# All pairs of the first half mixed by quarters of the PE array

## The chip, the cores and the metric

The kernel runs on one core of one Trainium2 chip. The metric is device time in microseconds (us). Five engines run their own instruction streams and meet by semaphores: TensorE (PE in the profile, with its weight loads as PEld), VectorE (DVE), ScalarE (ACT), GpSimd (POOL) and SyncE (SP, which here issues nearly all transfers).

## The reference, cut to what matters

The input x is a batch of 32 samples of 64 tokens by 1024 features in float32. Two blocks follow each other, each with a residual:

```python
def reference(...):
    # block 1: c is the 64 x 64 condition matrix picked by the sample's index
    y = einsum('bct,bcd->bdt', x, cond_weights[itok])      # mixes the 64 tokens of a sample
    x = x + ffn(y)            # silu(y @ w1 + b1) * (y @ w2 + b2), then @ w3 + b3
    # block 2: a linear layer with a LoRA picked by the index, then a mixture of LoRA experts
    z = x @ W + (x @ A[itok]) @ B[itok]
    x = x + z @ W_org + sum_e coeff[b, e] * (z @ down[e]) @ up[e]
    return x
```

The change lies in the first line, the mixing of the 64 tokens of each sample.

## The kernel before

The batch is worked in two halves (h = 0, 1) of 16 samples, which are 8 pairs of samples (c = 0 to 7; PAIRS is 8). Each half goes through six stages (up0, up1, down, lin, exp, expup). A stage is a two by two block product done with seven products (Strassen's scheme in Winograd's form), which are numbered n = 0, 1, 2, ... through the whole kernel. Each product is four or six groups of four chunks, and each chunk is three 128 by 128 by 512 matmuls (lines 715 to 717), since float32 operands are split into a high and a low part: ACT rounds the high part (s_hi for activations, t_hi for weights), and DVE subtracts it to get the low part (s_lo, t_lo).

A pair of samples is one tile of 128 partitions (two samples of 64 tokens) by 1024 features. Its mixing matrix, `mix[:, c, :]`, is 128 by 128 with the two 64 by 64 condition matrices on its diagonal and zeros elsewhere. There are two ways to mix a pair. In the full way (line 818) each of the 8 column blocks of 128 features is one matmul of the whole array against the whole matrix, zeros included. By quarters (line 827, `mix_quarters`) each column block is four matmuls of 64 by 64, one for each quarter of the array, against the two condition matrices only. A float32 matmul stands as two records in the trace, so a pair has 16 records in the full way and 64 by quarters. Either way the results fill two PSUM banks, and ACT copies them into r (`copy_mixed`, line 990); only the order in which it reads and writes differs.

At the start of the program the order is this.

- SP issues the transfers without waiting for anything: the condition matrices, pairs 1 to 3, the first half of weight block 11 (line 599), pairs 4 and 5, the second half of block 11, pairs 6 and 7, then weight blocks 21, 12 and 22 (line 547). ACT issues pair 0. The queue serves them in turn.
- PE runs five warm-up matmuls (line 872), mixes pairs 0 to 5 (`mixing`), does groups 0 and 1 of product 0, mixes pairs 6 and 7 (`mixing_between`), does groups 2 and 3, and goes on with products 1, 2, 3. Each pair waits for its matrix, for its transfer and, from pair 4 on, for the copies that free its banks.
- ACT copies pairs 0 to 2, rounds the first half of block 11 (line 957), copies pair 3, rounds the activations of product 0 in four pieces (line 1000) and the second half of block 11, copies pairs 4 and 5, rounds the activations of product 1 (line 925) and then block 21 for product 1 (line 957).
- DVE subtracts behind ACT in the same order (line 1047), then makes sums of weight blocks (line 1159: T1 from blocks 12 and 11, T2 from block 22 and T1, each in two parts, in the order T1, T2, T1, T2), then S1 and S2, sums of activations (lines 1093 and 1097). S2 is the activation operand of product 2 and T2 its weight operand. Both are split by ACT and DVE in turn before product 2 can start.
- POOL copies the condition matrices of the first half into mix, waits until all 8 pairs are mixed (`mixed_full`), and then copies those of the second half (line 517).

For h = 1 every pair is mixed by quarters. For h = 0 pairs 5, 6 and 7 are, and pairs 0 to 4 are mixed in the full way.

Of the kernel before, what the change touches and what calls it, by code (L numbers as in the profile page):

```python
# [238 lines left out]

def by_quarters(h, c):
    return h > 0 or c >= 5

def dve_scales(n):
# [49 lines left out]
def build(nc, x_pairs, x_t, idx, cond_t, b_upgate, b_down, lora_a, lora_b, keys_t, wq_t,  # L295
# [3 lines left out]
    with ExitStack() as ctx:  # L299
# [407 lines left out]
        def tensor_engine(pe):  # L707
# [98 lines left out]
            def mixing():  # L806

                for c in range(PAIRS - len(MIX_LATE)):
                    bank = mix_bank(0, c)
                    wait_mixing(0, c)  # L810
                    if c >= 4:
                        pe.wait_ge(mixed_copied, c - 1)
                    if by_quarters(0, c):
                        mix_quarters(0, c, bank)
                        continue
                    out = banks[:, bank:bank + 2, :].rearrange("p a (k m) -> p (a k) m", m=P)
                    for k in range(K):
                        last = pe.matmul(out[:, k, :], x_pair(0, c)[:, k * P:(k + 1) * P], mix[:, c, :], start=True, stop=True)  # L818
                    last.then_inc(mixed_full, 1)
# [93 lines left out]
        def scalar_engine(act):  # L913
# [66 lines left out]
            def copy_mixed(h, c):  # L980
                t, bank = c // (PAIRS // 2), mix_bank(h, c)
                act.wait_ge(mixed_full, h * PAIRS + c + 1)
                base = first_block(h, True) + 2 * t
                dst = r[:, base:base + 2, :].rearrange("p a (k n) -> p (a k) n", n=TN)
                dst, src = dst[:, :, c % 4 * P:(c % 4 + 1) * P], banks[:, bank:bank + 2, :]
                if not by_quarters(h, c):
                    src = src.rearrange("p a (k m) -> p (a k) m", m=P)
                else:
                    dst, src = dst.rearrange("p k (j m) -> p j k m", m=S), src.rearrange("p j (k m) -> p j k m", m=S)
                act.copy(dst, src).then_inc(mixed_copied, 1)  # L990
# [440 lines left out]
```

## Time and profile before

| what | value |
|---|---|
| time, median of 3 runs | 974.87 us (974.63 to 975.2) |
| span of the profiled execution | 972.9 us |
| PE busy | 967.4 us, 99% |
| DVE busy | 799.9 us, 82% |
| ACT busy | 406.2 us, 42% |
| mean DMA rate over the span | 87 GB/s |
| DMA rate in the first 24 us once it runs | about 410 GB/s |

The profiled execution has a span but no timed figure of its own. The median of the timed runs is 1.97 us above the span, which is taken for what lies around it. Times in rows are counted from the start of the span. A busy PE is not always an advancing PE: matmuls overlap in the records, so the chain of waits, which counts each only until the next begins, is the better view of how long a group of matmuls holds the engine up.

### The profile page before, as it was taken

What the parts mean: (1) busy time and instruction counts of PE and PEld (TensorE: products, weight loads), DVE (VectorE), ACT (ScalarE), POOL (GpSimd) and SP (SyncE); (2) the same over time, 40 slices, a digit from 0 to 9 for tenths busy, and PEclk for the clock granted to TensorE, in tenths of its full rate; (3) what the DMA queues carried; (4) which work ended last, traced back from release to release, by engine and by line L of the source; (5) the groups of instructions that cost most, each with busy time, mean ns of one, the idle gap of its engine ahead of it and who ended that gap; (6) DMA issues with size and microseconds to landing.
All of it is one profiled execution on the core that took longest, in us unless ns stands there. A gap on an engine that the chain in (4) does not pass through costs nothing.

```text
span 972.9 us, 13604 instructions
## 1 busy us (share of the span) xinstructions
PE 967.4 (99%) x5318; PEld 798.8 (82%) x5318; DVE 799.9 (82%) x647; ACT 406.2 (42%) x376; POOL 33.8 (3%) x63
## 2 busy tenths in 40 slices
PE   9999999999999999999999999999999999999998
PEld 8788888888888888888888888888888888888886
DVE  4977877998867897778787888789987879886987
ACT  6643553443345433332356444543333543323221
POOL 2500000000000000000110000000000000000001
PEclk9999999999999999999999999999999999999999
DMA  9032044025012102240541211521340131022013
GB/s 356 3 116 80 1 166 180 19 75 187 24 44 105 69 1 65 76 185 0 196 153 44 87 44 46 213 87 31 119 154 1 44 130 44 1 74 79 0 44 130
DMA packets 23342, 84.49 MB, mean 87 GB/s; under 512 B 2722, under 2 KB 6834, under 8 KB 17522
## 3 DMA queue, kind: packets, MB, share of 16 engines
q1 hardware_dynamic: 21024, 75.77, 21.4%
q0 software_dynamic: 2112, 7.36, 2.1%
q8 instruction: 43, 0.70, 0.3%
q10 hardware_dynamic: 146, 0.52, 0.2%
q14 instruction: 17, 0.14, 0.0%
HBM read 75.25 MB, written 8.39 MB: 86 GB/s over the span
## 4 chain that ended last, share of the span: by engine, by line
PE 99%; DVE 0%; issue 0%
PE banks L715 32%; PE banks L717 31%; PE banks L716 31%; PE banks L777 1%; PE banks L827 1%; PE banks L818 1%; PE banks L796 1%; PE banks L872 0%; PE banks L851 0%; PE banks L867 0%; DVE r L1180 0%; DVE r L1049 0%; PE banks L861 0%; PE banks L857 0%
## 5 line engine op out<-in xcount | busy, mean ns | idle before, releaser
L715 PE MATMUL banks<-s_hi,t_hi 128*128 128x512 f32 x1344 | 525.8, 391 | 0.7 <-issue 0.7
L716 PE MATMUL banks<-s_lo,t_hi 128*128 128x512 f32 x1344 | 523.2, 389 | 0.0
L717 PE MATMUL banks<-s_hi,t_lo 128*128 128x512 f32 x1344 | 523.0, 389 | 0.0
L715 PEld LDWEIGHTS banks<-s_hi,t_hi 128*128 128x128 f32 x1344 | 252.2, 188 | 55.2 <-issue 2.2
L717 PEld LDWEIGHTS banks<-s_hi,t_lo 128*128 128x128 f32 x1344 | 252.3, 188 | 53.0
L716 PEld LDWEIGHTS banks<-s_lo,t_hi 128*128 128x128 f32 x1344 | 252.3, 188 | 51.7
L1047 DVE TENSOR_TENSOR t_lo<-w,t_hi 128x1024 fp32r<-128x1024 f32 x134 | 160.0, 1218 | 12.1 <-ACT t_hi L957 12.1
L1175 DVE TENSOR_TENSOR r<-banks,r 128x1024 f32<-128x1024 f32 x102 | 123.5, 1220 | 44.2 <-PE banks L717 41.0
L957 ACT CAST t_hi<-w 128x1024 fp32r<-128x1024 f32 x134 | 136.6, 1048 | 50.2 <-PE banks L717 42.2
L925 ACT CAST s_hi<-st 128x2048 fp32r<-128x2048 f32 x40 | 76.6, 1914 | 177.0 <-PE banks L717 121.6
L1047 DVE TENSOR_TENSOR s_lo<-st,s_hi 128x2048 fp32r<-128x2048 f32 x40 | 91.6, 2290 | 44.9 <-ACT s_hi L925 44.9
L925 ACT CAST s_hi<-r 128x2048 fp32r<-128x2048 f32 (+1 forms) x35 | 61.7, 1767 | 155.0 <-PE banks L717 155.0
L1047 DVE TENSOR_TENSOR s_lo<-r,s_hi 128x2048 fp32r<-128x2048 f32 (+2 forms) x39 | 76.3, 1962 | 21.9 <-ACT s_hi L925 21.4
L957 ACT CAST t_hi<-we 128x1024 fp32r<-128x1024 f32 x34 | 35.3, 1053 | 71.6 <-PE banks L717 64.6
L1159 DVE TENSOR_TENSOR w<-w 128x1024 f32<-128x1024 f32 x50 | 59.8, 1219 | 0.0
L969 ACT COPY r<-banks 128x1024 f32<-128x1024 f32 x40 | 40.3, 1008 | 15.9 <-PE banks L717 10.0
L1047 DVE TENSOR_TENSOR t_lo<-we,t_hi 128x1024 fp32r<-128x1024 f32 x34 | 41.0, 1221 | 0.3
L1200 DVE TENSOR_TENSOR r<-banks,r 128x1024 f32<-128x1024 f32 x14 | 17.0, 1223 | 23.9 <-PE banks L717 23.9
L925 ACT CAST s_hi<-we 128x1024 fp32r<-128x1024 f32 x8 | 8.4, 1050 | 43.0 <-DVE we L1097 19.2
L1190 DVE SCALAR_TENSOR_TENSOR r<-banks,b_dn_sb,r 128x512 f32<-128x512 f32 x32 | 22.3, 745 | 4.6 <-PE banks L717 4.6
L1097 DVE TENSOR_TENSOR st<-st,r 128x2048 f32<-128x2048 f32 x10 | 22.9, 2295 | 1.0
L1159 DVE TENSOR_TENSOR we<-w 128x1024 f32<-128x1024 f32 x18 | 22.1, 1226 | 1.9 <-issue 0.5
(89 smaller groups left out, 402.4 us busy)
## 6 DMA issues: line engine op xcount, KB each, us to landing
w<-w_up_in SPq DMA_DIRECT2D x15, 1024.0 KB, 5.2
w<-w_base_in SPq DMA_DIRECT2D x10, 1024.0 KB, 4.8
w<-w_down_in SPq DMA_DIRECT2D x8, 1024.0 KB, 5.5
r<-x_t_in SPq DMA_DIRECT2D x8, 1024.0 KB, 6.8
w<-w_lin_in SPq DMA_DIRECT2D x8, 1024.0 KB, 5.1
out_t<-r POOLq DMA_DIRECT2D x14, 512.0 KB, 3.6
st<-x_pairs_in SPq DMA_DIRECT2D x11, 512.0 KB, 5.8
we<-w_expin_in SPq DMA_DIRECT2D x10, 512.0 KB, 4.5
```

The lines of the kernel that those rows point to most:

```text
L715: pe.matmul(out, w_hi, x_hi, start=start, stop=False, skip_group_check=True)
L716: pe.matmul(out, w_hi, x_lo, start=False, stop=False, skip_group_check=True)
L717: return pe.matmul(out, w_lo, x_hi, start=False, stop=stop, skip_group_check=True)
L925: act.copy(s_hi[:, slot, cols], s_source(n)).then_inc(s_hi_done, 1)
L957: act.copy(t_hi[:, T_ID[n, j] % 4, :], t_source(n, j)).then_inc(t_hi_done, 1)
L969: act.copy(half_block(n, at), half_banks(n, at)).then_inc(snapped, 1)
L1047: return dve.tensor_tensor(out, value, hi.bitcast(F32), ALU.subtract)
L1097: dve.tensor_tensor(upper, lower, a[0], ALU.subtract).then_inc(s_made, 1)
L1159: dve.tensor_tensor(out, left, right, ALU.subtract).then_inc(t_made, 1)
L1175: dve.tensor_tensor(half_block(n, at), half_banks(n, at), half_block(n, at), ALU.add).then_inc(summed, 1)
L1190: dve.scalar_tensor_tensor(out=group_block(n, at), in0=banks[:, bank_of(n, at), :], scalar=b_dn_sb[:, m:m + 1], in1=group_block(n, at), op ...
L1200: dve.tensor_tensor(e_block(to), half_banks(n, 2), e_block(base), ALU.add).then_inc(summed, 1)
```

## The change

```diff
@@ -239,7 +239,7 @@
 def by_quarters(h, c):
-    return h > 0 or c >= 5
+    return True
```

`by_quarters` is asked at two places: by PE's `mixing` for pairs 0 to 5 of the first half, and by ACT's `copy_mixed`, which must read the banks in the order in which they were written. With the change pairs 0 to 4 of the first half take the quarters too: 5 times 8 full matmuls go, and 5 times 32 matmuls of 64 by 64 come. Waits, order of instructions, banks and transfers stay as they are.

## Rows read from the trace of the kernel before

**Rows 1.** Page, chain that ended last: share of the span by engine

```profile
PE 99%; DVE 0%; issue 0%
```

**Rows 2.** Waits of PE, whole span: waiter, releaser, us in total, times, longest

```profile
PE banks L872 <- DVE r L1049: 1.4, 1, 1.4
PE banks L715 <- issue: 0.7, 1, 0.7
```

**Rows 3.** Chain of work in order of time, first 30 us: start, us, what

```profile
1.45 4.53 PE banks L872 x10
5.98 9.15 PE banks L818 x80
15.13 1.09 PE banks L827 x64
16.22 0.43 PE banks L715
...
21.90 2.04 PE banks L827 x128
```

**Rows 4.** Chain of work, 25 to 60 us, around the start of product 2

```profile
40.49 0.66 issue
41.15 0.47 PE banks L715
41.61 0.23 PE banks L716
```

**Rows 5.** Timeline of DVE, 20 to 65 us: start, us, instruction, [idle before <-releaser]

```profile
21.29 2.29 DVE L1047 TENSOR_TENSOR s_lo<-r,s_hi 128x2048 fp32r<-128x2048 f32 x1 [2.33 <-ACT s_hi L925]
23.50 2.35 DVE L1047 TENSOR_TENSOR t_lo<-w,t_hi 128x1024 fp32r<-128x1024 f32 x2
25.77 1.26 DVE L1159 TENSOR_TENSOR w<-w 128x1024 f32<-128x1024 f32 x1
27.13 1.25 DVE L1159 TENSOR_TENSOR we<-w 128x1024 f32<-128x1024 f32 x1
...
37.58 2.29 DVE L1047 TENSOR_TENSOR s_lo<-st,s_hi 128x2048 fp32r<-128x2048 f32 x1 [2.03 <-ACT s_hi L925]
39.79 2.43 DVE L1047 TENSOR_TENSOR t_lo<-we,t_hi 128x1024 fp32r<-128x1024 f32 x2
```

**Rows 6.** Timeline, all engines, first 40 us: the rows of ACT

```profile
12.50 1.05 ACT L957 CAST t_hi<-w 128x1024 fp32r<-128x1024 f32 x1
...
14.50 2.18 ACT L1000 CAST s_hi<-r 128x512 fp32r<-128x512 f32 x4
...
19.34 1.91 ACT L925 CAST s_hi<-r 128x2048 fp32r<-128x2048 f32 x1
...
21.62 1.99 ACT L957 CAST t_hi<-w 128x1024 fp32r<-128x1024 f32 x2 [0.37 <-DMA w<-w_up_in]
```

**Rows 7.** The same timeline: SP's issues (start, us to issue, transfer, count)

```profile
3.25 0.48 SPq L599 DMA_DIRECT2D w<-w_up_in  x1
3.78 0.91 SPq L568 DMA_DIRECT2D r<-x_pairs_in  x2
...
6.21 1.38 SPq L547 DMA_DIRECT2D w<-w_up_in  x3
```

**Rows 8.** DMA issues at 3.3, 4.4, 6.4, 7.4 us: KB, us from issue to landing

```profile
w<-w_up_in SPq DMA_DIRECT2D x1, 512.0 KB, 7.7
...
r<-x_pairs_in SPq DMA_DIRECT2D x1, 512.0 KB, 9.3
...
w<-w_up_in SPq DMA_DIRECT2D x1, 1024.0 KB, 15.4
...
w<-w_up_in SPq DMA_DIRECT2D x1, 1024.0 KB, 19.4
```

**Rows 9.** Line 990, first 60 us: ns min/median/max, first and last start

```profile
L990 ACT COPY r<-banks x8: 1005/1013/1023, 8.0 to 25.3; 128x1024 f32<-128x1024 f32 x8
```

**Rows 10.** POOL: line 517 in the first 60 us, its timeline 23 to 45 us

```profile
L517 POOL COPY mix<-cond_sb x24: 228/232/2285, 5.0 to 42.4; - x24
...
24.98 2.31 POOL L517 COPY mix<-cond_sb  x3 [7.16 <-issue]
```

**Rows 11.** Stages: us, PE, PEld, DVE, ACT, POOL busy (x), PEclk, DMA share, GB/s

```profile
0.00:5.00 5.00, 3.56 (x8) 2.86 (x9) 1.50 (x4) 1.28 (x1) 0.23 (x6) 1.00 0.54 147
5.00:10.00 5.00, 5.00 (x39) 4.41 (x38) 1.19 (x7) 1.21 (x2) 1.32 (x6) 1.00 1.03 410
```

## Prediction

> **What bounds the kernel now.** Begin with the end: in the chain that ended last nearly the whole span is PE [rows 1]. So the time is what PE computes plus what it waits. The table of PE's own waits names two places in the whole span [rows 2]: 1.4 us before the warm-up, and 0.7 us ahead of one L715. The second is what this change meets. The chain places it: the last matmul of product 1 is followed by 0.66 us of "issue", and product 2 begins at 41.15 us [rows 4]. From there PE is not stopped again. The end therefore stands 972.9 - 41.15 = 931.75 us behind the start of product 2, and any edit ahead of that point is worth what it moves this start.
>
> What does product 2 wait for? The timeline of DVE shows it. Its weight operand comes out of the t_lo that begins at 39.79 us; the first of the two takes 2.43 / 2 = 1.22 us and ends at 41.01, which is 0.14 us before PE moves. Ahead of it stands the s_lo at 37.58, and ahead of that a row of sums from 25.77 us on, one behind the other [rows 5]. So product 2 hangs on DVE's chain and not on PE, which is there 0.7 us early.
>
> **What the change removes and adds on PE.** The chain gives five full pairs 9.15 us, 1.83 us each; pair 5, by quarters, holds PE 1.09 us, and pairs 6 and 7 together 2.04 us, 1.02 each [rows 3]. At 1.05 us a pair, the five pairs need 5 x (1.83 - 1.05) = 3.9 us less of PE. The copies are the same for both kinds: all eight lie between 1005 and 1023 ns, three of them of pairs by quarters [rows 9]. Their cost changes by nothing.
>
> **How much of the 3.9 us reaches product 0.** Not all, since the pairs now run into their own transfers. Pair 5 is the second of two issues that begin at 3.78 us and take 0.91 [rows 7], so it is issued at 4.24 to 4.3 and lands 9.3 us later [rows 8], at 13.6 us. With 0.14 us from a release to PE's start (as at product 2) it begins at 13.75 and takes 1.09, and product 0 starts at 14.85 us or so in place of 16.22 [rows 3]. PE is 1.35 us early there; the other 2.55 us have become waiting between pairs.
>
> ACT must not be later than that. Its first rounding of weights stood at 12.50 [rows 6], behind the copy of pair 2. That copy now ends before 11 us, and the weights (issued at 3.25, 7.7 us to land [rows 7, 8]) are there at 10.95. So ACT's chain moves from 12.50 to about 11.05, 1.45 us earlier: the pieces of product 0 from 14.50 to 13.05, and with 2.18 / 4 = 0.55 us for the first piece and about as much for its low part the first operand is ready near 14.3, before PE asks. The rounding for product 1 moves from 19.34 to about 17.9 [rows 6].
>
> **How much of that reaches product 2.** Here the gain meets two more transfers. ACT's rounding of block 21 (the row at 21.62, which waited for the transfer [rows 6]) cannot move: the block is the first of three issues from 6.21 us and lands 15.4 us later, at 21.6 [rows 7, 8]. On DVE the s_lo of product 1, now at 21.29, follows ACT's rounding and moves to 19.85, ending at 22.15. The two t_lo behind it began at 23.50 only because that s_lo ended then; now the first follows ACT's first rounding, done at 21.62 + 1.05 = 22.67, and starts at 22.70. This is 0.80 us gained on DVE: T1 could begin at 24.97 in place of 25.77 and T2 at 26.33 in place of 27.13 [rows 5].
>
> But T2 needs block 22. That is the third of those issues, at 6.21 + 2 x 0.46 = 7.13 us, and lands 19.4 us later [rows 7, 8]: 26.5 us. With up to 0.14 us again from a landing to the work that waits, T2 starts at 26.55 to 26.65 in place of 27.13. **So 0.53 us is left.** Everything behind T2 is a chain of DVE and ACT work whose lengths do not change, so product 2 starts at 40.6 in place of 41.15. PE, which ends product 1 some 1.35 us earlier, waits there 0.7 + 1.35 - 0.53 = 1.5 us, twice as long as before.
>
> The sum: 3.9 us less work on PE, of which 2.55 go to waits for pairs and 0.8 to a longer wait ahead of product 2; 0.53 us reach the end. 972.9 - 0.53 = 972.4 us of span; with the 1.97 us that lie around it, 974.87 - 0.53 = 974.3 us.
>
> **What else moves.** POOL waits until all pairs are mixed, and so begins to fill mix for the second half about 1.3 us earlier than 24.98, beside DVE's work. Its copies take 0.23 us alone and up to 2.29 us there [rows 10], while DVE's sums beside them take 1.25 and 1.26 us against 1.22 [rows 5]. So POOL loses and DVE hardly; the cost is bounded by 0 and one such copy, 0.23 us, and I take 0, since the nearest DVE rows show 0.04. The Trainium skill (SBUF — State Buffer, Who interferes with whom) says that a VectorE instruction with two SBUF inputs and a GpSimd one that reads SBUF exclude each other for a whole instruction, and that the one issued first wins. By it DVE could lose one 0.23 us copy at each such meeting, and the time would be 974.5 instead of 974.3 if it met one behind T2; the rows above show the stretched copies on POOL's side.
>
> PE changes from full matmuls to quarters and back as often as before, only the first time ahead of pair 0 and not of pair 5: no term for it.
>
> **Rivals.**
>
> *PE loses its clock in the mixing (slower).* In the first 4.5 us the ten warm-up records of 256 columns take 4.53 us, 453 ns each, and the next records, of 128 columns, 114 ns [rows 3]: 1.77 ns a column against 0.89, the lower (1.2 GHz) and the higher (2.4 GHz) of the two levels, though the granted clock reads 1.00 in both stretches [rows 11]. PE had worked without a break before the pace rose. With the change it works 1.05 us and then waits for a transfer, and waits over a microsecond between pairs 3 and 4. If the pace stayed low, a pair would take 2.1 us, six end at 5.98 + 12.6 = 18.6 us, 2.4 late; a further stretch as long as the warm-up at half pace costs 4.53 / 2 = 2.3. Less the 0.7 us of slack, product 2 starts 4.0 us late: 978.9 us. It decides against the change as soon as PE loses more than 0.7 + 1.35 = 2.05 us of what was worked out above. Against it: the pace was up at the first pair, quarters held 1.02 to 1.09 us at both their places [rows 3], and after the wait ahead of product 2 the next matmuls step by 0.23 us as before [rows 4]. The Trainium skill (TensorE: Matmul & The Clock Gate, Part 1) says that half rate is the resting state and activity lifts it; this wait shows that a short pause does not undo that, and no row shows a pause of 1.5 us. Chance 0.04.
>
> *Nothing arrives.* If block 22 lands half a microsecond later in most executions, or DVE's chain is held by POOL, T2 starts where it did: 974.9 us. For it: the bound is a transfer, and all of the 0.53 hangs on its landing. Against: the landing is worked out from an issue and a duration of this trace. Chance 0.10.
>
> *PE sets product 2.* If DVE's chain did not hold it, PE would give the whole 1.35 + 0.7 = 2.05 us: 972.8 us. T2 would then have to start at 25.1, 1.4 us before block 22 lands. Chance 0.03. That the change does not do what it says can hardly be: the two callers ask the same function.
>
> **How the numbers follow.** The forecast has 0.83. Its own range: from 0.8 us gained (DVE's own limit, a block 22 that lands early) to 0.3 (0.23 lost to POOL), with the 0.3 us by which the timed runs scatter about their median: 973.8 to 974.9. With "nothing arrives" and its scatter the range is 973.7 to 975.2 us; the clock and the PE case stay outside. A measurement of this kernel can tell about 0.2%, 1.95 us, from no change. Faster by more than that is the PE case alone, 0.03; slower is the clock case, 0.04; the rest, 0.93, is within.
>
> **What would show it.** In the changed kernel's chain or timeline: pairs at about 1.05 us, each behind its transfer, and product 0 at 14.85; ACT's first rounding at 11.05 and its rounding of block 21 still at 21.62; DVE's t_lo at 22.7 and T2 at 26.6; product 2 at 40.6 behind a wait of 1.5 us on PE; the same 931.75 us from there to the end. T2 at 27.1 means that nothing arrived; records of quarters at twice the spacing of pair 5 mean the clock; a wait anywhere behind product 2 means that a slack I took for safe was none.

## The result, and the profile after

The changed kernel takes 980.73 us (980.1 to 981.14), the kernel before, run beside it, 975.2 us. The ratio is 1.0059, with a 95% interval of 1.0048 to 1.0069: 5.5 us slower. The profiled execution spans 979.1 us, 6.2 us more than before. Ratios are of fast executions alone, which leaves out one of the twelve of the kernel with spread quarters below: it took 2845 us, and the median of 974.94 us given there is 974.82 without it.

Three lines of the page of the changed kernel: the busy time of PE and its number of instructions, the clock granted to PE in 40 slices of 24.5 us, and the chain by engine.

```profile
PE 967.5 (99%) x5558; PEld 798.6 (82%) x5558; DVE 800.0 (82%) x647; ACT 406.7 (42%) x376; POOL 31.2 (3%) x63
...
PEclk7999999999999999999999999999999999999999
...
PE 98%; issue 1%; DMA 1%; SPq 0%; DVE 0%
```

PE is as busy as before over the whole span. The chain has got 1% of "issue", time in which an engine waits for nothing that the profile shows, where [rows 1] had 0%, and the clock is below its full level in the first slice. So the place is the start. The table of PE's waits over the whole span (waiter, releaser, us in total, times, longest) says how much:

```profile
PE banks L827 <- issue: 6.0, 2, 3.2
...
PE banks L827 <- DMA st<-x_pairs_in: 0.3, 1, 0.3
PE banks L827 <- DVE mix L1057: 0.2, 1, 0.2
```

Two waits of 6.0 us together, at matmuls of the mixing by quarters, without a releaser. The wait ahead of product 2 that stood in this table before [rows 2] is gone: PE is now the late one there. The chain of the first 50 us (start, us, what) places the two:

```profile
8.41 1.16 PE banks L827 x64
9.57 0.10 issue
9.67 0.53 PE banks L827 x19
10.20 3.21 issue
13.41 3.68 PE banks L827 x126
17.09 2.82 issue
19.91 1.56 PE banks L827 x47
21.47 0.72 PE banks L715
22.19 0.43 PE banks L716
...
28.91 2.09 PE banks L827 x128
```

The first stands behind record 19 of 64 of pair 3, the second inside pair 5. No semaphore is waited for inside a pair, so neither a transfer nor a copy can be what PE waits for there. What follows each pause is slow as well: 126 records take 3.68 us, 29 ns each, where the 64 records of pair 2 took 1.16 us, 18 ns each, and the first matmuls of product 0 step by 0.43 us, not by 0.23 as in [rows 4]. The stretches of 5 us show the clock (us, busy of PE, PEld, DVE, ACT, POOL, PEclk, DMA share, GB/s):

```profile
5.00:10.00 5.00, 4.32 (x214) 3.62 (x212) 1.33 (x7) 2.40 (x3) 1.17 (x5) 1.00 1.00 388
10.00:15.00 5.00, 1.79 (x73) 1.65 (x66) 1.22 (x1) 1.68 (x2) 3.07 (x10) 0.66 1.00 391
15.00:20.00 5.00, 2.18 (x82) 1.99 (x78) 3.29 (x5) 4.96 (x7) 0.94 (x4) 0.50 1.04 412
20.00:25.00 5.00, 5.00 (x56) 4.11 (x57) 1.13 (x3) 3.55 (x4) 0.00 (x0) 0.50 0.91 375
25.00:30.00 5.00, 5.00 (x90) 4.10 (x92) 5.00 (x4) 2.25 (x3) 0.00 (x0) 0.97 0.02 10
```

Up to 10 us PE has its full clock. The mean of 0.66 over the next 5 us puts the fall to the lower of its two levels, 1.2 GHz, near 11.6 us, 1.4 us behind the beginning of the first pause; the mean of 0.97 over the last 5 us puts the return near 25.3.

The sum closes. Product 0 starts at 21.47 in place of 16.22 [rows 3], 5.25 us late. From there to the next pairs it takes 28.91 - 21.47 = 7.44 us, against 21.90 - 16.22 = 5.68 before: 1.76 more at the low clock. That is 7.0 us, less the 0.7 us that PE used to wait ahead of product 2: 6.3, against 6.2 in the span.

What is at 10.2 us? Between the two pauses PE executes 126 matmul records and as many weight loads, 252, and the waits ahead of pairs 4 and 5, which stand in the trace as four records: 256 instructions. The page has a queue named "instruction" (q8), with 43 packets of 0.70 MB before and 45 of 0.74 MB now, 16 KB each, which is 64 bytes for each of 256. So the pauses lie one block of code apart; the edge of a block is meant, in what follows, as the place between its last instruction and the first of the next. In the DMA queues (queue, packets, MB, share) such a packet stands between 10.8 and 11.8 us in the changed kernel:

```profile
q1 hardware_dynamic: 105, 0.39, 101.8%
q8 instruction: 1, 0.02, 5.5%
```

and between 18.5 and 19.8 us, as the first one of the program, in the kernel before:

```profile
q1 hardware_dynamic: 76, 0.50, 96.0%
q8 instruction: 1, 0.02, 5.3%
```

A pair by quarters is 128 instructions, half a block, where a full pair is 32. The Trainium skill (Runtime: NRT & Kernel Launch, Instruction fetch mechanics) says that an engine's code is refilled in blocks of 16 KiB, 256 instructions, the next one fetched while the present one runs, so that crossing an edge is mostly hidden. The block agrees with this trace to the instruction; that it is hidden holds for the products, where a block lasts 126 x 0.23 = 29 us, and not here, where it lasts two pairs.

The theory for the experiments: PE runs out of code, because the next block, asked for ahead of its use, has to pass through DMA engines full of data; the pause then costs twice, since the clock falls. The rivals: the clock falls first, under small matmuls with short waits; or arriving transfers disturb the quarters. The order in time already speaks against the first: the clock falls 1.4 us behind the beginning of the first pause.

### The profile page after: what moved, and what is told of

Read it like the earlier page. It is cut to its first block, busy times and chain, and to the rows that moved or that the text cites. A ratio compares the mean times of both kernels' runs of the same rounds, so it can differ in the third digit from the quotient of the medians.

```text
span 979.1 us, 14084 instructions
## 1 busy us (share of the span) xinstructions
PE 967.5 (99%) x5558; PEld 798.6 (82%) x5558; DVE 800.0 (82%) x647; ACT 406.7 (42%) x376; POOL 31.2 (3%) x63
## 4 chain that ended last, share of the span: by engine, by line
PE 98%; issue 1%; DMA 1%; SPq 0%; DVE 0%
PE banks L715 32%; PE banks L717 31%; PE banks L716 31%; PE banks L827 2%; PE banks L777 1%; PE banks L796 1%; DMA st<-x_pairs_in 1%; PE banks L851 0%; PE banks L867 0%; DVE r L1180 0%; SPq L522 0%; SPq L568 0%; PE banks L861 0%; PE banks L857 0%
```

## The experiments

### The same pairs with half the instructions

```diff
-                for k in range(K):
-                    for q in range(2):
-                        for j in range(2):
-                            ... 64 x 64 block (j, q)
+                for k in range(K):          # first half of the batch
+                    for j in range(2):
+                        rows = slice(j * S, (j + 1) * S)
+                        pe.matmul(banks[:, bank + j, k * S:(k + 1) * S],
+                                  x_pair(h, c)[rows, k * P:(k + 1) * P], mix[rows, c, rows], ...)
```

> All pairs of the first half mixed by 64 x 128 halves: the same columns streamed and the same two row groups at work as with quarters, but half the instructions (64 loads and matmuls a pair, not 128). Rival 1 (short pauses between small matmuls let the clock fall, which the pauses inside pairs only follow): halves make the same short pauses, the clock falls all the same, over 978 us. Rival 2 (a conflict of quarters with the arriving transfers): pauses stay where they are in time, near 10 and 17 us.

Measured: 976.65 us, 1.0018 of before (1.0009 to 1.0027). The forecast of 974.3 to 974.7 us was missed. The chain of the profiled execution has no pause of this kind, but this tells less than was hoped, since the halves are not as fast as quarters:

```profile
6.08 20.68 PE banks L827 x192
```

The profiled execution, at 988.14 us far above the other eleven, ran the whole mixing at the low level: the matmuls of product 0 behind it still step by 0.43 us up to 31 us, and by 0.23 from 31.7 us on. (The granted clock reads 1.00 all the while, as it does over the slow warm-up in [rows 11].) 192 records in 20.68 us are 3.45 us a pair; at the high level this would be about 1.72, an estimate by halving, hardly less than the 1.83 of a full pair [rows 3]. So instructions are saved and no time is won; what slows the halves, and why the other eleven are 1.9 us above the kernel before, no kept trace shows. The pauses are gone, as the theory says, but pairs this slow would hide a block in any case: inconclusive.

### Only pair 4 added to the quarters

```diff
-    return h > 0 or c >= 5
+    return h > 0 or c >= 4
```

> Only pair 4 is added to the quarters (pairs 0 to 3 full). Theory: about 404 instructions ahead of product 0 and 452 at its middle; the block edge near 442 falls into product 0 and the next, 256 later, just ahead of the end of pair 7. No pause in the mixing of pairs 0 to 5; product 0 near 15.8 us (pair 5 waits for ACT's copy of pair 3); a pause of 1 to 3 us in the last records of pair 7 near 23 us, since those 256 instructions are used up in some 4 us after their block comes into use; time 975 to 977.5 us. Rival (the pauses come from pairs that wait for transfers, or from the clock): no pause at pair 7, 974.3 to 974.8 us.

Measured: 977.23 us, 1.0023 (1.0013 to 1.0033). The nine executions scatter from 975.12 to 978.42 us, and the profiled one is the slowest of them. Its chain around pairs 6 and 7, and its table of PE's waits:

```profile
21.50 1.92 PE banks L827 x118
23.42 1.92 issue
25.34 0.44 PE banks L827 x10
25.78 0.73 PE banks L715
```

```profile
PE banks L827 <- issue: 3.0, 2, 1.9
```

The pause stands ten records ahead of the end of pair 7, where counting had put it. With the waits that stand in the trace, 705 instructions of PE lie ahead of it, and 449 ahead of the first pause of the changed kernel: 256 more, one block. It comes with no pair waiting for a transfer there and no earlier fall of the clock: the granted clock is 1.00 from 20 to 25 us, and 0.66 from 25 to 30. The table names a second wait of 1.0 us that was not foreseen. It lies at 498.13 us, behind record 87 of the last two pairs of the second half, which are mixed by quarters in every one of these kernels. With 96 instructions more ahead, the edges of the blocks stand elsewhere in the whole program, and one has come to lie in the middle of those quarters: 6337 instructions lie ahead, which is 449 + 23 x 256. So part of the 977.23 us, about 1 us, is a cost that the expectation did not have.

### Twenty instructions more ahead of the mixing

```diff
-WARM = 5
+WARM = 10
...
-                pe.matmul(banks[:, 7, 0:2 * P], ones[:, 0:P], ones[:, P:3 * P], start=True, stop=True)
+                pe.matmul(banks[:, 7, 0:P], ones[:, 0:P], ones[:, P:2 * P], start=True, stop=True)
```

> The changed kernel with ten warm-up matmuls of 128 columns in place of five of 256: the same time of warm-up, 20 instructions more ahead of the mixing. Theory (pauses stand at fixed counts of instructions): both pauses move 10 matmul records earlier: the first from behind record 19 of pair 3 to behind record 9, the second equally, still 126 records behind the first; lengths about 3.3 and 2.9 us, time 980 to 981.5 us. Rival (a moment in time, a transfer or the clock sets them): the first stays at 9.98 us and after record 19.

Measured: 980.76 us, one execution. The chain:

```profile
1.45 4.63 PE banks L872 x20
6.08 3.58 PE banks L827 x192
9.66 0.04 issue
9.70 0.35 PE banks L827 x9
10.06 3.51 issue
13.57 3.15 PE banks L827 x126
16.72 3.26 issue
19.98 1.86 PE banks L827 x57
```

The first pause has moved from behind record 19 to behind record 9, and the second still stands 126 records on. Counted with the warm-up, 221 matmul records lie ahead of the first pause in both kernels (10 + 192 + 19 and 20 + 192 + 9), and 449 instructions. In time it moved by 0.14 us alone (10.06 against 10.20), so it is the count that tells here; the pause of the kernel of pair 4, at 23.42 us, shows that the moment is not fixed. The pauses belong to a count of instructions and not to a moment.

### An empty data queue

```diff
+            if h == 0:
+                return st[:, 0, 0:D]                # in x_pair: every pair reads pair 0's tile
...
-            for c in range(1, 4):
-                load_x(0, c)
+            sp.wait_ge(mixed_full, 4)               # the weight blocks wait; pairs 1 to 7 are not loaded
```

> The changed kernel, in which all pairs of the first half read the tile of pair 0, pairs 1 to 7 are not loaded, and no weight block is loaded until four pairs are mixed; so the data queue is empty while PE mixes pairs 0 to 3 (the output is not the reference's, and everything behind starts later, so only the pause counts). Pairs then follow each other without a wait and the edge near 442 instructions is reached near 9.4 us. Theory A (the block waits behind data in the DMA engines): its transfer starts some 2 us after it is asked for and not 4, so the pause in pair 3 ends near 11.5 us and is about 2 us long. Theory B (the fetch takes 6 us by itself): it ends near 13.4 us and is about 4 us long.

Measured, in one execution: its chain, and its code packet between 8.3 and 9.4 us:

```profile
6.08 3.89 PE banks L824 x211
9.96 0.69 issue
10.65 0.94 PE banks L824 x45
```

```profile
q8 instruction: 1, 0.02, 5.0%
```

After the same 211 records of the mixing (3 x 64 + 19) the pause is 0.69 us and not 3.21, and it ends at 10.65 us and not at 13.41. The packet runs some 2.5 us earlier, although the 211 records were done only 0.24 us sooner than in the changed kernel. With nothing else in the queue the block comes nearly in time: the greater part of the pause, 2.5 of 3.2 us, is the wait of code behind data. The effect is larger than theory A had it (11.5 us). The run takes away the arriving transfers as well, and would by itself not rule out that they disturb the quarters; but the pause stays at the same record, and the packet of code moves with its end (some 2.5 and 2.8 us).

### A pause without a lack of instructions

```diff
                 for c in range(PAIRS - len(MIX_LATE)):
                     bank = mix_bank(0, c)
                     wait_mixing(0, c)
+                    if c == 3:
+                        pe.wait_ge(w_loaded[0], 16)
```

This is the kernel before, so the pairs are full.

> The kernel before (pairs 0 to 4 full), with PE made to wait ahead of pair 3 for the second half of weight block 11, which lands near 15 us: a pause of 3.7 us that has nothing to do with instructions. Theory (a pause of this length lets the clock fall to its lower level, and it stays there some 4 to 12 us; this is the second half of what the change costs): pairs 3 and 4 and part of product 0 step at twice the time, product 2 late by 3.7 + 2.3 to 4 - 0.7, time 980 to 982 us. Rival (the clock fell for another reason, the small matmuls): only the pause less the slack is lost, 3.0 us, 977.8 us.

Measured: 979.85 us, span 978.1, one execution. The table of waits, and the stretches of 2 us behind the pause:

```profile
PE banks L820 <- DMA w<-w_up_in: 3.6, 1, 3.6
```

```profile
16.00:18.00 2.00, 2.00 (x16) 2.00 (x16) 0.00 (x0) 0.00 (x0) 0.85 (x4) 0.80 1.08 433
18.00:20.00 2.00, 2.00 (x12) 2.00 (x11) 0.01 (x1) 1.67 (x3) 0.00 (x0) 0.50 1.02 400
20.00:22.00 2.00, 2.00 (x64) 1.88 (x67) 2.00 (x4) 2.00 (x4) 0.00 (x0) 0.85 1.00 418
```

Work begins again at 15.8 us. The mean of 0.80 puts the fall of the clock near 17.2 us, 1.4 us later, and the mean of 0.85 puts its return near 20.6. The lower level costs 1.8 us here (pairs 3 and 4 take 5.44 us, not 3.66), a little less than expected. A pause of this length is enough to bring the clock down, with full matmuls and with no lack of code. So in the changed kernel, where the clock falls behind the beginning of a pause of 3.2 us, the low clock needs no cause of its own.

### Fewer quarters, spread

```diff
-    return True
+    return h > 0 or c not in (2, 3)
```

> The changed kernel with pairs 2 and 3 full again, 192 instructions less ahead of product 0. Theory: the edge near 442 falls into pair 4 at some record near 51, at 13.2 us, when the block asked for near 7 us is about there: a pause of 0 to 0.6 us in place of 3.2; the next edge, in pair 6 near 20.9 us, finds its block there; the clock stays up. Product 0 near 14.9 to 15.4 us, product 2 near 40.6, held by block 22 as forecast: 974.2 to 974.6 us. Rival (what costs is the short wait of quarters for each pair, or the clock under them): pairs 0, 1 and 4 still do both, above 976 us.

Measured: 974.94 us, 0.9999 (0.9990 to 1.0007) of before. The two pauses in the first half's mixing are gone, and with them the whole loss. But the gain that was forecast is not there either. The chain, the waits of PE, and the issue of pair 4's transfer (KB, us to landing):

```profile
3.88 9.83 DMA r<-x_pairs_in
13.71 0.25 issue
13.96 1.16 PE banks L827 x64
...
15.22 1.16 PE banks L827 x64
16.39 0.42 PE banks L715
```

```profile
PE banks L827 <- DMA r<-x_pairs_in: 1.9, 1, 1.9
...
PE banks L715 <- issue: 0.2, 1, 0.2
```

```profile
r<-x_pairs_in SPq DMA_DIRECT2D x1, 512.0 KB, 9.8
```

Pair 4 lands 9.8 us behind its issue, in the changed kernel 9.8 as well, and in the kernel before 8.5. In the four kernels of this study in which a block of code is moved near 11 us, pair 4 lands at 13.6 to 13.7 us, in the other five that load it at 12.3 to 13.1. Pair 5 follows it, and product 0 starts at 16.39, no sooner than before [rows 3]. That the block is what delays this transfer is argued from this coincidence, and from later pairs in two kernels whose block comes later: the kernel of pair 4 (block near 16.3 us, pair 7 at 19.3 and not 17.6) and that of the halves (block near 15.6 us, pair 6 at 18.0 and not 16.2). No run of its own was made for it.

A part of the gain does arrive, and is lost elsewhere. ACT and DVE are ahead of before, T2 begins at 26.82 us and not 27.13 (forecast 26.6), and product 2 starts at 40.84 and not 41.15, behind the last wait in the table. But in the last two pairs of the second half, as in the kernel of pair 4, a block's edge has come to lie inside the quarters:

```profile
493.91 1.92 PE banks L827 x119
495.82 0.19 issue
496.01 0.38 PE banks L827 x9
```

These 128 records hold PE for 2.49 us, against 2.04 in the kernel before; 6593 instructions lie ahead of the wait, 449 + 24 x 256. The 0.31 us gained and the 0.45 lost leave 0.14, where the span is 0.2 us longer (973.1 against 972.9).

### DVE's order, alone and with the spread quarters

```diff
-        found += [(to, "T1", 0), (to, "T2", 0), (to, "T1", 1), (to, "T2", 1)]
+        ... for product 2 of the first stage: T1, T1, T2, T2, and S1 and S2 between the T1 and the T2
```

> The kernel before, in which DVE makes both T1 first, then S1 and S2 and only then both T2, for product 2 of the first stage alone. Theory (before, product 2 is held by DVE's chain, 0.7 us behind PE): S2 comes 2.4 us earlier and T2 no longer waits for block 22 ahead of it, so product 2 starts when PE is there, near 40.5 us: 0.6 to 0.8 us less than before, 974.0 to 974.2 us. Rival (the chain only changes its order and T2 is now late): no gain or slower, 974.8 us or more.

> Both of the two kernels beside it: pairs 2 and 3 full, the others by quarters, and DVE's order T1, T1, S1, S2, T2, T2. Theory: PE's 1 to 1.35 us ahead of product 0 now reach product 2, which starts near 39.2 us with no wait: 1.6 to 2.0 us less than before, 972.7 to 973.2 us. Rival (block 22 or DVE still holds product 2): no faster than the better of the two beside it, 974.0 us.

Measured: the order alone 974.29 us, 0.9993 (0.9984 to 1.0002); with the spread quarters 974.82 us, 1.0000 (0.9992 to 1.0009). In the first, this is all that is left in the table of PE's waits:

```profile
PE banks L873 <- DVE r L1050: 1.4, 1, 1.4
```

The wait ahead of product 2 [rows 2] is gone. So DVE's chain was what held product 2, and the 0.8 us lower median is of the size of that wait; the interval takes in no change. With the quarters nothing is added, and the forecast of 972.7 to 973.2 us was missed. Pair 4 lands 9.4 us behind its issue, at 13.64 us, and product 0 comes no earlier. (The trace puts PE's wait of 1.3 us there down to an ACT copy that ends at 13.70, but pair 4 needs the first three copies only, and the third ends at 11.83.) The same edge in the second half costs the same 0.45 us. No version here is faster than the kernel before by more than the measurement can tell.

## Why the prediction was wrong

- **Where the time is set.** Right. The end follows the start of product 2: its second matmul (the first still shows the wait) starts at 41.61 us before [rows 4] and at 47.82 in the changed kernel, and from there to the end it is 931.3 us in both.
- **What holds product 2.** Right for the kernel before, as the reordered sums show; in the changed kernel it never came to that.
- **PE's price of a pair, 1.05 us.** The step that failed. The price was taken from places where one or two such pairs stand between long products. While the code is there it holds within a tenth: 1.16 us for pair 2. Five more of them in a row use 640 instructions where 160 were, and the sum had no term for where these come from: that they are at hand was put at no cost, without a reason. The 3.9 us to be saved were turned into 6.0 us of waiting for code and about 4 us of low clock (29 against 18 ns a record in the mixing, 1.76 us in product 0).
- **How much reaches product 0, 1.35 us.** Wrong even without the pauses. With them gone product 0 starts at 16.39 and not 14.85, since pair 4 lands 1.3 us later. The working took the landings over from the trace of before as if they were fixed, yet the code now comes between them; that it is the code that delays pair 4 is argued above and not shown by a run of its own.
- **ACT, DVE, POOL.** ACT's first rounding came at 11.08 against 11.05 forecast. The later steps can't be judged in the changed kernel, as all of them wait for the mixing. With the pauses gone the step through DVE is borne out in kind: T2 is 0.31 us earlier where 0.53 was forecast, and product 2 with it.
- **The rivals.** The clock rival gave 978.9 us and had 0.04. Its price was near by luck, as it came from pairs at a low pace throughout and had no wait for code; its cause was not: with pairs 0, 1, 4 and 5 by quarters and short waits between them the clock stays up; the pauses for code bring it down. "Nothing arrives" did not happen, and "PE sets product 2" only with its sign turned round: PE sets it by coming late. The rival that was missing is the one with a row on the profile's page: the instruction queue in the list of DMA queues.

## What to carry to other kernels

Splitting a matmul into smaller ones that run side by side multiplies instructions, and an engine that goes through 256 of them in a few microseconds needs the next 16 KB of code in that time (here two pairs by quarters, some 2.3 us), while the queues are full of data: before splitting, count the instructions per microsecond against the packets of the instruction queue. A pause inside a run of instructions that wait for no semaphore, with equal counts of instructions between such pauses, is the sign; adding a few instructions ahead of it and seeing it move is the test. The same quarters cost 1.02 us a pair where long matmuls stand between them and no edge falls inside, and more where transfers fill the queue; and any change of the number of instructions moves the edges of all later blocks, which cost 0.45 and about 1 us at 496 and 498 us here, half a program behind the change.

## What was not expected of the hardware

- With a full data queue a block of code came some 2.5 us later than with an empty one, and PE went on 2.8 us later (13.41 against 10.65 us). Where a block passed near 11 us, the transfer of pair 4 took 9.4 to 9.8 us to land, and 8.5 to 8.9 where none did.
- After a wait of 3.6 us PE first ran on at the high level for 1.4 us, and only then went down, for some 3 us (stretches 16 to 22 us above).
- A pair by 64 x 128 halves is hardly cheaper than a full one: 3.45 us at the low clock in the one trace, against twice 1.83, an estimate for a full pair at that clock.
